# Attention: layer-norm statistics of batches 1 to 7 computed together in batch 0

### What is the reference?

```python
def _layernorm(x, axis=-1, eps=1e-05):
    m = jnp.mean(x, axis=axis, keepdims=True)
    v = jnp.var(x, axis=axis, keepdims=True)
    return (x - m) / jnp.sqrt(v + eps)

# attention, 16 heads of 16
q, k, v = (split_heads(xn @ W.T + b) for W, b in ((Wq, bq), (Wk, bk), (Wv, bv)))
attn = softmax(einsum('bhqd,bhkd->bhqk', q, k) * 0.5)
out = merge_heads(einsum('bhqk,bhkd->bhqd', attn, v))
x = x + (out @ Wo.T + bo)          # with xn = _layernorm(x)
...                                # three more layers, each on _layernorm(x)
```

### What was edited?

`all_stats_dve` runs once, at the end of group 0 of batch 0: it takes the statistics of the 14 tiles of batches 1 to 7 and their reciprocal square roots, on tiles of 128x14 where there were 128x2, into a slice of `small`. `all_apply_dve` takes the place of `prep_apply` for the later batches and reads mean and rstd from that slice; in the loop the batch number is in a register. `STEPS_ATTN`, the number of linked steps in a batch of the loop, goes from 17 to 0.

```diff
-STEPS_ATTN, STEPS_GDN, STEPS_POOL = 17, 121, 194
+STEPS_ATTN, STEPS_GDN, STEPS_POOL = 0, 121, 194
...
-                if G == 0 and prep is not None:
-                    prep_stats(dve, steps, prep)
-                    prep_rsqrt(steps)
+                if G == 0 and a_first(a):
+                    all_stats_dve(dve, steps)
                 if G == 1 and prep is not None:
-                    prep_apply(dve, a + 1, prep)
+                    all_apply_dve(dve, a + 1, prep)
+
+        def a_first(a):
+            return isinstance(a, int) and a == 0
+
+        ln = small[:, 0:NTILE * 10]
+        lst6 = view(ln[:, 0:6 * NTILE], "p (i n) -> p i n", i=NTILE)
+        lmu, lvar, ltmp, lrs = (view(ln[:, n * NTILE:(n + 1) * NTILE], "p (i n) -> p i n", n=1) for n in range(6, 10))
+
+        def all_stats_dve(dve, steps):
+
+            for i in range(TT, NTILE):
+                ins = nc.vector.bn_stats(lst6[:, i, :], x[:, i, :])
+            steps.link(ins)
+            st, mu_, va_, tm_ = (z[:, TT:, :] for z in (lst6, lmu, lvar, ltmp))
+            nc.vector.tensor_tensor(mu_, st[:, :, 1:2], st[:, :, 4:5], ALU.add)
+            nc.vector.tensor_tensor(tm_, st[:, :, 1:2], st[:, :, 4:5], ALU.subtract)
+            steps.link(nc.vector.tensor_tensor(va_, st[:, :, 2:3], st[:, :, 5:6], ALU.add))
+            nc.vector.tensor_scalar(mu_, mu_, 0.5, None, ALU.mult)
+            nc.vector.tensor_scalar(va_, va_, 1.0 / D, LN_EPS, ALU.mult, ALU.add)
+            steps.link(nc.vector.scalar_tensor_tensor(tm_, tm_, 0.25, tm_, ALU.mult, ALU.mult))
+            steps.link(nc.vector.tensor_tensor(va_, va_, tm_, ALU.add))
+            rsqrt(steps, nc.vector, lrs[:, TT:, :], va_, tm_)
+
+        def all_apply_dve(dve, c, b):
+
+            at_least(dve, xt_ps, c)
+            for t in range(TT):
+                xi, m_, r_ = (z[:, bass.ds(2 * b + t, 1), :] for z in (x, lmu, lrs))
+                ins = nc.vector.tensor_scalar(xn[:, t, :], xi.rearrange("p a n -> p (a n)"), m_.rearrange("p a n -> p (a n)"),
+                                              r_.rearrange("p a n -> p (a n)"), ALU.subtract, ALU.mult)
+            ins.then_inc(normed, 1)
```

### Where does the old version spend its time?

How to read it: one execution, slowest core, us unless ns; L and a number is a source line. 1 busy time by engine, 2 the same in 40 slices (tenths; PEclk the granted TensorE clock), 3 DMA queues, 4 the chain that set the end, 5 groups by cost and what they waited for, 6 DMA issues and landing times.

```text
span 2028.6 us, 37420 instructions
## 1 busy us (share of the span) xinstructions
PE 1739.5 (86%) x10964; PEld 1456.6 (72%) x10964; DVE 1309.2 (65%) x3843; ACT 918.3 (45%) x3071; POOL 918.5 (45%) x2063
## 2 busy tenths in 40 slices
PE   3778887999557999999998999999999997789990
PEld 2556566867335888888887888888878886678770
DVE  3676774322586888788887888878878863433222
ACT  2665662133334555546555456555555542211330
POOL 1544551600645654673574465456556544106006
PEclk9998997999777999999999999999999998869995
DMA  9200000223310111111111121111211121302224
GB/s 332 115 0 0 0 1 1 85 87 102 95 23 13 30 43 43 35 32 41 34 40 44 27 50 31 43 35 35 48 25 40 43 44 30 131 1 107 81 94 129
DMA packets 153895, 111.11 MB, mean 55 GB/s; under 512 B 109808, under 2 KB 139632, under 8 KB 152944
## 3 DMA queue, kind: packets, MB, share of 16 engines
q1 hardware_dynamic: 147568, 92.14, 16.0%
q0 software_dynamic: 6144, 16.79, 2.5%
HBM read 79.78 MB, written 34.21 MB: 56 GB/s over the span
## 4 chain that ended last, share of the span: by engine, by line
PE 73%; DVE 12%; issue 5%; POOL 4%; ACT 3%; DMA 2%; SPq 1%; DVEq 0%; POOLq 0%; ACTq 0%
PE bank L1240 9%; PE bank L1697 5%; PE bank L1406 5%; PE bank L922 5%; PE bank L866 4%; PE bank L945 3%; PE bank L1621 3%; PE bank L1578 3%; PE bank L1338 3%; PE bank L1453 3%; PE bank L1475 2%; PE bank L893 2%; POOL arena L1083 2%; PE bank L428 2%; PE bank L445 2%
## 5 line engine op out<-in xcount | busy, mean ns | idle before, releaser
L1264 DVE SCALAR_TENSOR_TENSOR arena<-bank,convw,arena 128x255 f32<-128x255 f32 (+2 forms) x768 | 327.9, 476 | 19.3 <-ACT arena L1254 10.3
L1240 PE MATMUL bank<-xT,big 128*128 128x256 f32 x1024 | 251.0, 391 | 3.1 <-issue 2.0
L1524 POOL TENSOR_TENSOR arena<-arena 128x126 f32<-128x126 f32 (+22 forms) x496 | 178.0, 359 | 128.2 <-DMA arena<-in_eye 92.9
L1240 PEld LDWEIGHTS bank<-xT,big 128*128 128x128 f32 x1024 | 194.5, 197 | 28.8 <-issue 2.4
L1526 POOL TENSOR_TENSOR arena<-arena 128x126 f32<-128x126 f32 (+22 forms) x496 | 184.4, 372 | 38.9
L682 POOL TENSOR_TENSOR arena<-arena,rsums 128x512 f32<-128x512 f32 x128 | 130.0, 1040 | 144.3 <-DVE rsums L540 144.3
L1254 ACT ACTIVATE arena<-bank,convw 128x256 f32<-128x256 f32 x256 | 105.6, 468 | 177.9 <-PE bank L1240 177.7
L1670 POOL TENSOR_TENSOR arena<-arena,small 128x1024 f32<-128x1024 f32 x32 | 60.7, 1898 | 276.6 <-DVE small L1662 275.6
L1083 POOL DMA_INDIRECT arena<-ys_rows,posi x64 | 61.5, 961 | 247.2 <-DMA ys_rows<-arena 228.3
L623 ACT ACTIVATE arena<-bank,negmax 128x256 f32<-128x256 f32 x256 | 118.4, 477 | 74.9 <-DVE negmax L534 71.6
L1406 PE MATMUL bank<-big,xT 128*128 128x256 f32 x512 | 126.1, 389 | 0.0
(11 more groups left out here) (286 smaller groups left out, 4380.2 us busy)
## 6 DMA issues: line engine op xcount, KB each, us to landing
wout<-in_wout SPq DMA_DIRECT2D x32, 512.0 KB, 4.1
arena<-xs_rows SPq DMA_DIRECT2D x26, 384.0 KB, 3.3
ys_rows<-arena SPq DMA_DIRECT2D x78, 128.0 KB, 1.7
arena<-u_blocks SPq DMA_DIRECT2D x32, 256.0 KB, 3.9
xs_rows<-in_zero SPq DMA_DIRECT2D x1, 4992.0 KB, 35.8
arena<-in_wde SPq DMA_DIRECT2D x2, 2048.0 KB, 16.9
big<-in_wqkv SPq DMA_DIRECT2D x1, 4096.0 KB, 18.5
u_blocks<-arena SPq DMA_DIRECT2D x128, 32.0 KB, 1.6
```

The lines of the kernel that those rows point to most:

```text
L1240: ins = nc.tensor.matmul(b[:, j, :], wqkv[:, k, w0 + j * P:w0 + (j + 1) * P], xT2[:, par, k, :], start=(k == 0), stop=(k == KD - 1))
L1264: ins = nc.vector.scalar_tensor_tensor(y[:, j, back:], b[:, j, 0:T - back], convw[:, 2 * p + s, 2 * e + j, TAPS - 1 - back:TAPS - back], y ...
L1524: psteps.link(nc.gpsimd.tensor_tensor(t, Yb[:, 0:nt, k:k + 1].to_broadcast([P, nt, w]), Ub[:, k, k + 1:].unsqueeze(1).to_broadcast([P, nt, ...
```

### What were the times without the change?

| what | value |
|---|---|
| time, median of 3 runs (lowest, highest) | 2024.67 us (2023.11, 2031.83) |
| the profiled execution: its own time, its span | 2030.42 us, 2028.6 us |
| whole span: busy PE, DVE, ACT, POOL | 86%, 65%, 45%, 45% |
| 100 to 140 us (attention loop): busy PE, DVE, ACT, POOL of 40 us | 32.25, 27.02, 24.24, 18.94 us |
| granted TensorE clock in 100 to 140 us | 0.91 |

### What was predicted before the run?

It took a chain of waits between VectorE, ScalarE and TensorE to bound the attention batches, no engine being full. 20.6 us gained less 4.3 us gave 16 us; less 2 us, it predicted 2010.5 us, range 2003 to 2019.

### Faster or slower?

The kernel now needs 1.4% less time.

The changed kernel takes 1999.28 us in the median (1993.46 to 2002.04) against 2026.83 us for the kernel before, run beside it. The ratio is 0.9862, with a 95% interval of 0.9838 to 0.9885: 23 to 33 us are gone, 27.5 us in the medians.

A forecast was written before the change was run, and what follows sets the result against it.

The forecast's parts named there:

- the chain that sets the time of a loop batch: Attention loop: next batch's statistics, about 5.1 us, stand in a chain passing between VectorE, ScalarE and TensorE.
- 3.4 of their 5.1 us: End of group 0, each loop batch: next maxima could begin at about 107.96 us instead of 111.43, 3.4 us less.
- Its product over six batches, 20.6 us: Attention loop: six batches each gain 3.4 us, put at 20.6 us together.
- ScalarE for no limit: Before group 1's maxima: ScalarE's last work ends at 108.52 us; first exponentials follow the maxima's start by 0.8 us.
- the first batch would pay 4.3 us: Batch 0: twelve more bn_stats cost about 4.0 us, the small operations on 128x14 cost 0.3 us for all.
- up to a microsecond that would be hidden: Loop's applying operations: register-addressed mean and rstd lie ahead of maxima waiting 0.99 us for TensorE, hiding about a microsecond.
- The rival that rested on them, 2025 us: Loop: register-addressed scalars cost some 3.7 us more per batch, giving back 16 us; chance of within 0.5%: 0.19.
- the last term: Whole kernel: 2 us taken off the gain for small new waits and a slightly lower TensorE clock.
- the clock term: TensorE: made denser by the change, it would run at a slightly lower clock; part of the 2 us taken off.

### Why was the prediction wrong in size?

The forecast said that the statistics of the next batch stood in the chain that sets the time of a loop batch, and that taking them out would be faster. That was right: with them put back into the changed kernel, unused, the kernel took 2034.18 us against 1999.28 us.

It said that 3.4 of their 5.1 us would come back in each batch, since the next maxima also wait for scores that TensorE starts only after the last exponentials. In the batch that it read, the maxima did start 3.47 us earlier, 6.58 us after those of group 0 (the first of a batch's four groups of heads) instead of 10.05 us. Its product over six batches, 20.6 us, is a small slip: 3.4 us gives 20.4 us, 3.47 us gives 20.8 us. It held ScalarE for no limit, as the exponentials follow the maxima's start by 0.8 us; no row that it names shows this, but the traces do, 0.82 us before and after.

It said that the first batch would pay 4.3 us. That batch became 4.9 us longer. Of this 3.7 us stand ahead of the maxima of group 1: twelve more bn_stats took 3.9 us, and the small operations behind them, forecast to cost 0.3 us more on 14 columns, took 3.7 us in all where they had taken 4.0 us on 2 columns. The other 1.2 us stand in the groups behind, at a lower granted clock; the kernel with TensorE's gap filled, whose first batch is that of the kernel before, shows the same 1.2 us, so they need not come from the change.

It gave the applying operations, whose scalars now come from addresses in registers, up to a microsecond that would be hidden. They took 1.06 us a pair where the old ones had taken 0.73 us. But the old ones took 1.08 us with TensorE's gap filled, and the new ones 0.73 us with the statistics back in the loop: the length goes with the time at which they run, beside an instruction of GpSimd or not, and not with the registers. The rival that rested on them, 2025 us, fell with that.

The step that failed is the last term: 2 us were taken off for new waits and for "a slightly lower clock of a denser TensorE". No row had shown such a fall, and the sign of the clock term was wrong. In the kernel before, the statistics held a VectorE copy for which TensorE waited 2.5 to 2.6 us in group 1 of each of the six loop batches. Behind that wait the granted clock fell: over group 1 it was 0.62 to 0.80 on average, made up of stretches at 1.2 and at 2.4 GHz, and the second half of v, the product that gives the values, took 1.88 to 2.08 us where its first half, eight matmuls of the same shape, had taken 1.06 us. After the change that wait is gone, the granted clock in group 1 is 1.00, and the second half of v takes 1.16 us. A denser TensorE was granted a higher clock: over 65 to 260 us it was busy for 164.5 us at 0.98, against 155.1 us at 0.90 before.

So the main cause of what was missed is that the statistics also slowed TensorE: they opened a wait behind which its clock fell, and about 13 us of the gain are that clock. It is shown by a kernel that left the statistics in the loop and only filled TensorE's gap with matmuls of no use: 2013.09 us, ratio 0.992 (0.9891 to 0.9949), and the six loop batches went from 216.4 to 204.7 us, nearly all of it in group 1. A second kernel, the changed one with 13 of the old operations put back in each loop batch, shows the price within one run: group 1 took 6.8 us in the four batches in which the clock stayed at 1.00, and 9.1 us in the two in which it fell.

With this the sum closes. A batch at full clock with the statistics in it would take 10.05 + 6.81 + 8.70 + 7.76 = 33.3 us for its four groups, the second term from the kernel with the filled gap; the changed kernel's takes 30.3 us. So about 3.0 us a batch, 18 us for six, is the chain itself, a little less than the 20.6 us forecast, as a group 1 that starts late catches up 0.5 us. The loop gained 31.4 us, so about 13 us are the clock's: 12 us in group 1, as the filled gap shows, and the small rest by subtraction. With 4.9 us lost in the first batch, that leaves 26.5 us; the medians show 27.5.

The Trainium skill, "TensorE: Matmul & The Clock Gate", section "HAM oscillation — how this bites in real kernels", tells of a loop in which a wait for a transfer left TensorE idle in every round and its clock was cut in every round. The trace of the kernel before agrees, with waits of 2.5 to 2.6 us for a VectorE copy: all six loop batches show one, and group 1 took 8.4 to 9.1 us in each of them, where it takes 6.8 us with the gap filled. The Trainium skill, "TensorE: Matmul & The Clock Gate", section "Part 1: The HAM clock gate", says that activity of the array releases its clock from 1.2 to 2.4 GHz; the 1.06 and 2.08 us of the two halves of v agree with that factor.

What stays open is group 0. It took 10.05 to 10.1 us in three loop batches and 11.2 to 11.5 us in three before the change, much the same with the gap filled, and after the change 6.6 us in four batches and 7.4 and 7.9 us in two. In the slow ones the granted clock was 0.81 to 0.89. TensorE had waited 2.0 us for ScalarE ahead of every one of them, slow or not, so that wait alone does not decide it. It was not tried to take it away.

### What carries over to other kernels?

Work that holds one engine can also cost the speed of another: before pricing a change that removes a wait, read the granted clock of the stretch behind the wait, and compare the same matmuls ahead of it and behind it. Where they differ by two, the clock fell between them, and the difference may come on top of the gain; a kernel that only fills the wait tells whether it does. Chains of small dependent operations were cheaper here in one wide pass: an operation and its wait took 0.21 us on 14 columns and 0.20 us on 2.

### What was not expected of the hardware?

In each loop batch of the kernel before, one of the first operations of the statistics on VectorE took 0.55 to 1.05 us instead of 0.16 us (L310, L311 or L312, not always the same). Each time it ended 0.02 us after an instruction of GpSimd's scaling (L682) had ended, as here at 108.17 us:

```profile
105.11 3.06 POOL L682 TENSOR_TENSOR arena<-arena,rsums 128x512 f32<-128x512 f32 x3 [3.82 <-DVE rsums L540]
107.18 1.01 DVE L312 TENSOR_TENSOR varp<-stats 128x2 f32<-128x2 f32 x1
```

With only the 13 operations of the square root in their place, the first two were long, 0.56 to 0.91 and 0.95 to 0.96 us, and each again ended 0.01 to 0.03 us after an instruction of GpSimd. The bn_stats beside GpSimd kept their 0.41 us. In the changed kernel, where none of the chain is in the loop, no small operation there is that long. So by the traces these small operations stood waiting for GpSimd, and of the 5.1 us of statistics some 0.75 us were that wait; no run moved GpSimd's work to test it.
